# Layer 1's norm and quantisation computed in channel order instead of in token order

### Which function is being tuned?

```python
# layer 0: x = x + s * silu(ffn(xn)), ffn: 1024 -> 4096 (gelu) -> 1024, ternary weights
xn = _layernorm(x, axis=-1)                       # (x - m) / sqrt(v + 1e-5)
# bitlinear(xn, W, b):
w_scale = mean(abs(W)) + 1e-05
W_q = clip(round(W / w_scale), -1, 1) * w_scale
x_absmax = clip(max(abs(xn), axis=-1, keepdims=True), 1e-05, None)
s = 127 / x_absmax
x_q = clip(round(xn * s), -128, 127) / s
dt, b_t, c_t = ... einsum(x_q, W_q) + b ...       # then a recurrence over the tokens
g = silu(einsum(xn, w_ternary * scale))
x = x + s * g
```

### Which lines change?

The statistics are taken in channel order. A product of a matrix of 1/1024 with `X[g]` gives the mean of every token on all partitions. VectorE subtracts it chunk by chunk, ScalarE squares the difference and then takes its absolute value, TensorE sums the squares, and VectorE keeps a running maximum over the eight chunks. The one tile of maxima is transposed (four products), reduced, put on diagonals and spread to all partitions by a product. VectorE then subtracts the mean again, multiplies and rounds, chunk by chunk, and `l1` waits for each chunk. The absolute sums of layer 1's weights go half to ScalarE (before: a quarter).

```diff
         def act_abs(i):
-            return i % 4 == 3
+            return i % 2 == 1
...
# TensorE
                     for d in range(DC):
+                        if c == 0 and w == 0:
+                            e.wait_ge(s_q, g * DC + d + 1)
                         m = e.matmul(bank(w), l1q[4 * c + w][:, d * 128:(d + 1) * 128], src[:, d, :], start=(d == 0), stop=(d == DC - 1))
...
-            def ln2_at(g, p):
-                if 4 <= p < 8:
-                    tr_stat(g, p - 4)
-                if p >= 10 and (p - 10) % 4 == 0 and (p - 10) // 4 < TT:
-                    tr_norm(g, (p - 10) // 4)
-                if p >= 13 and (p - 13) % 4 == 0 and (p - 13) // 4 < TT:
-                    tr_back(g, (p - 13) // 4, False)
-                if p >= 16 and p % 4 == 0 and (p - 16) // 4 < TT:
-                    tr_back(g, (p - 16) // 4, True)
+            def ln2_at(g, p):
+                if p == 4:
                     e.wait_ge(s_t, (g + 1) * DC)
+                    for c in range(DC):
+                        e.wait_ge(s_cast, g * DC + c + 1)
+                        m = e.matmul(bank(4), oned[:], X[g][:, c, :], start=(c == 0), stop=(c == DC - 1))
+                    m.then_inc(s_mu, 1)
+                if 6 <= p < 14:
+                    c = p - 6
+                    e.matmul(bank(5), oned[:], sq2[c % 2][:], start=(c == 0), stop=(c == DC - 1))._wait_ge(s_sq2, g * DC + c + 1).then_inc(s_var, 1)
+                if p == 14:
+                    e.wait_ge(s_mx, DC * (g + 1))
+                    for tt in range(TT):
+                        m = e.matmul(ps[:, 3072 + 128 * tt:3072 + 128 * (tt + 1)], mxt[:, tt * 128:(tt + 1) * 128], identf[:], start=True, stop=True)
+                    m.then_inc(s_mxt, 1)
+                if p == 16:
+                    e.matmul(bank(7), onesf[:], dgt[:], start=True, stop=True)._wait_ge(s_dg, g + 1).then_inc(s_mxr, 1)
...
# VectorE
+            def centre(g, c):
...
+                e.tensor_sub(dB[c % 2][:], X[g][:, c, :], bank(4)).then_inc(s_dA2, 1)
+
+            def largest(g, c):
...
+                    e.tensor_max(mxt[:], mxt[:], src[:])._wait_ge(s_ab2, i + 1).then_inc(s_mx, 1)
...
+            def rows(g):
+                e.wait_ge(s_rs2, 2 * g + 2)
+                n = dv(e.tensor_mul(rrow[:], bank(7), rsr[:])._wait_ge(s_mxr, g + 1))
+                n = dv(e.tensor_scalar(rrow[:], rrow[:], 1e-5, 1.0 / 127.0, Alu.max, Alu.mult)._wait_ge(s_c, n))
...
+                n = dv(e.reciprocal(s1r[:], rrow[:])._wait_ge(s_c, n))
+                return dv(e.tensor_mul(s1r[:], s1r[:], rsr[:])._wait_ge(s_c, n))
+
+            def centre2(g, c):
+                e.tensor_sub(dB[c % 2][:], X[g][:, c, :], bank(4)).then_inc(s_dB, 1)
+
+            def quant(g, c, n):
...
+                e.tensor_mul(X[g][:, c, :], dB[c % 2][:], rsr[:]).then_inc(s_xn1, 1)
...
+                n = dv(e.tensor_mul(dB[c % 2][:], dB[c % 2][:], s1r[:]))
+                e.tensor_scalar(X[QS[g]][:, c, :], dB[c % 2][:], M23, M23, Alu.add, Alu.subtract)._wait_ge(s_c, n).then_inc(s_q, 1)
+
+            def ln2_at(g, p, n):
+                if 5 <= p < 13:
+                    centre(g, p - 5)
+                if 6 <= p < 14:
+                    largest(g, p - 6)
+                if p == 15:
+                    diags(g)
+                if p == 17:
+                    n = rows(g)
+                    centre2(g, 0)
+                if 18 <= p < 26:
+                    c = p - 18
+                    if c < DC - 1:
+                        if c:
+                            e.wait_ge(s_q, g * DC + c)
+                        centre2(g, c + 1)
+                    quant(g, c, n)
+                return n
...
# ScalarE
+            def moments(g, c):
+                i = g * DC + c
+                e.wait_ge(s_dA2, i + 1)
+                if c >= 2:
+                    e.wait_ge(s_var, i - 1)
+                e.activation(sq2[c % 2][:], dB[c % 2][:], Act.Square).then_inc(s_sq2, 1)
+                e.wait_ge(s_sq2, i + 1)
+                e.activation(dB[c % 2][:], dB[c % 2][:], Act.Abs).then_inc(s_ab2, 1)
+
             def rstd2(g):
...
+                e.activation(rsr[:], bank(5), Act.Ln, bias=c_eps)._wait_ge(s_var, DC * (g + 1)).then_inc(s_rs2, 1)
+                e.activation(rsr[:], rsr[:], Act.Exp, scale=-0.5)._wait_ge(s_rs2, 2 * g + 1).then_inc(s_rs2, 1)
...
             def ln2_at(g, p):
+                if 5 <= p < 13:
+                    moments(g, p - 5)
+                if p == 14:
+                    rstd2(g)
```

More of the change, by code:

```diff
@@ L62, in build_core @@
     c_identb = I("c_identb", [128, 128], BF16)
-    c_oned = I("c_oned", [128, N], BF16)
+    c_oned = I("c_oned", [128, 128], BF16)
     xnsp = nc.dram_tensor("xnspill", [128, DC, GW], BF16, kind="Internal").ap()
@@ L94, in build_core @@
         cbuf = (L["c0"], L["c1"])
-        x1n = (at("x1n0", YT, [128, D], F32), at("x1n1", YT + 4 * 2048, [128, D], F32))
-        xn1t = at("xn1tok", YT + 2 * 2048, [128, D], BF16)
-        qt = at("qtok", YT + 3 * 2048, [128, D], BF16)
+        dB = (L["z"], L["bu"])
+        sq2 = [at("sq2%d" % k, YT + 2 * 2048 + 1024 * k, [128, GW], BF16) for k in range(2)]
+        mxt, dgt, rsr, s1r = L["h"], L["ha"], L["c0"], L["c1"]
         xr = [at("xring%d" % k, YX + 2048 * k, [128, GW], F32) for k in range(3)]
@@ L105, in build_core @@
         owf = at("owf", YT + 6 * 2048, [N, D], F32)
-        dump2 = at("absdump2", YX + 5 * 2048, [128, D], BF16)
+        dump2 = at("absdump2", YX + 3 * 2048, [128, D], BF16)
         dump = at("absdump", YT + 6 * 2048, [128, 2048], BF16)
@@ L120, in build_core @@
         onesf = at("onesf", o + 768, [128, 128], F32)
[L121 to L130, removed]
+        oned = at("oned", o + 1280, [128, 128], BF16)
+        vp = at("vp", o + 1536, [128, 104], F32)
+        sm = at("sm", o + 1952, [128, 48], F32)
+        scl = at("scl", o + 2144, [128, 24], F32)
+        absc = at("absc", o + 2240, [128, 80], F32)
+        bst = at("bst", o + 2560, [128, 48], F32)
+        mv = at("mv", o + 2752, [128, 8], F32)
+        rs4 = at("rs4", o + 2784, [128, 8], F32)
+        amx = at("amx", o + 2816, [128, 8], F32)
         car = at("carry", HOLE + 512, [128, 24], F32)
@@ L174, in build_core @@
         s_o, s_t, s_x1, s_cast = sem("o_mm"), sem("ep_mul"), sem("ep_add"), sem("x1_bf")
[L175 to L178, removed]
+        s_mu, s_dA2, s_ab2, s_sq2, s_mx = sem("ln2_mean"), sem("ln2_centred"), sem("ln2_abs"), sem("ln2_square"), sem("ln2_max")
+        s_var, s_rs2, s_mxt, s_dg, s_mxr = sem("ln2_var"), sem("ln2_rstd"), sem("ln2_max_tr"), sem("ln2_max_diag"), sem("ln2_max_row")
+        s_dB, s_xn1, s_q = sem("ln2_centred_again"), sem("xn1_made"), sem("q_made")
         s_l1 = sem("l1_mm")
@@ L345, in _ @@
                     e.matmul(bank(kb + 1)[0:N, :], kvp[:, 512 + c * N:512 + (c + 1) * N], xs[n % 2][:], start=st, stop=sp)
-                    e.matmul(bank(kb + 2)[0:N, :], oned[:], xs[n % 2][:], start=st, stop=sp)
-                    e.matmul(bank(kb + 3)[0:N, :], oned[:], sqx[n % 2][:], start=st, stop=sp)._wait_ge(s_sq, n + 1).then_inc(s_kvm, 1)
+                    e.matmul(bank(kb + 2)[0:N, :], oned[:, 0:N], xs[n % 2][:], start=st, stop=sp)
+                    e.matmul(bank(kb + 3)[0:N, :], oned[:, 0:N], sqx[n % 2][:], start=st, stop=sp)._wait_ge(s_sq, n + 1).then_inc(s_kvm, 1)
             def scale(b, cols, k):
@@ L397, in l1 @@
                     for d in range(DC):
+                        if c == 0 and w == 0:
+                            e.wait_ge(s_q, g * DC + d + 1)
                         m = e.matmul(bank(w), l1q[4 * c + w][:, d * 128:(d + 1) * 128], src[:, d, :], start=(d == 0), stop=(d == DC - 1))
                     m.then_inc(s_l1, 1)
[L401 to L406, removed]
-                    e.wait_ge(s_t, (g + 1) * DC)
[L408 to L436, removed]
@@ L480, in _ @@
                 if g == 1:
-                    e.wait_ge(s_n2, 4)
-                    scale(4, scl[:, 2:5], 2)
+                    scale(3, scl[:, 2:5], 2)
                     e.wait_ge(s_scd, 3)
-                e.wait_ge(s_e3, 4 * g)
-                e.wait_ge(s_rrow, g)
                 e.wait_ge(s_gelu, (g + 1) * J)
@@ L495, in _ @@
                 ln2_at(G - 1, p)
-            e.wait_ge(s_e3, 4 * G)
-            e.wait_ge(s_rrow, G)
             for c in range(DC):
@@ L668, in l1_evac @@
                     e.wait_ge(s_alp, k)
-                e.wait_ge(s_rrow, g + 1)
                 e.scalar_tensor_tensor(L["z"][:], bank(0), wscl["dt"], rrow[:], Alu.mult, Alu.mult)._wait_ge(s_l1, 4 * k + 1).then_inc(s_z, 1)
@@ L714, in l1_tail @@
                 e.tensor_mul(cb[:], cb[:], L["gt"][:])._wait_ge(s_gate, k + 1).then_inc(s_y, 1)
[L716 to L719, removed]
-                if g:
-                    e.wait_ge(s_n2, 4 * g)
-                e.bn_aggr(mv[:, 2 * tt:2 * tt + 2], bst[:, 12 * tt:12 * tt + 12])._wait_ge(s_c, n).then_inc(s_bn2, 1)
@@ L724, in nmr2 @@
```

(135 more changed lines are left out.)

### What did one profiled run look like?

One profiled execution on the slowest core, in us unless ns is written; L12 is line 12 of the kernel. 1 busy time (PEld: TensorE's weight loads), 2 busy tenths in 40 slices (PEclk: granted clock), 3 DMA queues, 4 the chain that ended last, 5 costly groups with the idle time before them and its releaser, 6 DMA issues.

```text
span 1066.5 us, 11892 instructions; the slowest of 8 cores (1056.6 to 1066.5 us)
## 1 busy us (share of the span) xinstructions
PE 830.6 (78%) x3974; PEld 386.6 (36%) x3974; DVE 691.5 (65%) x1174; ACT 649.2 (61%) x829; POOL 95.0 (9%) x118
## 2 busy tenths in 40 slices
PE   2465669999688588768899999989999996467770
PEld 1432224443244233323354444435444442333220
DVE  5658669635565467776732589884238889539994
ACT  5778859756397475565477455457744455545651
POOL 0045200101100000100200001110000111000000
PEclk9999889999799899988999999999999999559785
DMA  8992189596766254776600044462003445202222
GB/s 256 343 339 87 60 247 324 165 303 224 204 218 210 94 143 98 150 122 122 109 20 1 1 30 44 48 64 54 1 1 19 43 59 60 30 1 12 28 21 20
DMA packets 31611, 116.61 MB, mean 109 GB/s; under 512 B 4352, under 2 KB 4608, under 8 KB 30272
## 3 DMA queue, kind: packets, MB, share of 16 engines
q1 hardware_dynamic: 21536, 88.58, 26.3%
q0 software_dynamic: 10016, 27.27, 20.2%
HBM read 98.01 MB, written 17.83 MB: 109 GB/s over the span
## 4 chain that ended last, share of the span: by engine, by line
PE 35%; issue 24%; ACT 15%; DVE 14%; DMA 8%; SPq 2%; POOL 1%; DVEq 0%; ACTq 0%; POOLq 0%
PE ps L362 15%; PE ps L398 12%; DMA stage<-l1p 4%; PE ps L460 3%; DMA stage<-w2p 3%; DMA w1f<-w1p 2%; ACT hq L896 2%; ACT stage L890 2%; ACT L917 2%; DVE l_c L675 1%; DVE l_c L710 1%; ACT absdump L825 1%; DVE l1q L640 1%; PE ps L372 1%; DVE l_ha L701 1%
## 5 line engine op out<-in xcount | busy, mean ns | idle before, releaser
L398 PE MATMUL ps<-xslot,l1q 128*128 128x512 bf16 x1024 | 252.2, 410 | 37.3 <-ACT l_gt L1024 18.6
L362 PE MATMUL ps<-xslot,w1q 128*128 128x512 bf16 x1024 | 244.8, 395 | 16.2 <-DVE w1q L635 8.4
L398 PEld LDWEIGHTS ps<-xslot,l1q 128*128 128x128 fp8e4 x1024 | 104.3, 104 | 180.3 <-issue 81.4
L372 PE MATMUL ps<-hq,w2q 128*128 128x512 bf16 x768 | 169.7, 379 | 0.0
L362 PEld LDWEIGHTS ps<-xslot,w1q 128*128 128x128 fp8e4 x1024 | 100.3, 101 | 138.3 <-issue 44.2
L896 ACT ACTIVATE hq<-ps,vp 128x512 bf16<-128x512 f32 x128 | 87.5, 693 | 75.8 <-PE ps L362 75.5
L372 PEld LDWEIGHTS ps<-hq,w2q 128*128 128x128 fp8e4 x768 | 75.2, 98 | 90.6
L1015 ACT ACTIVATE l_al<-l_al 128x512 f32<-128x512 f32 x32 | 20.2, 630 | 121.8 <-DVE l_al L682 121.8
L644 DVE TENSOR_REDUCE absc<-stage 128x1 f32<-128x1024 f32 x56 | 67.6, 1212 | 39.5 <-DMA stage<-l1p 29.3
L890 ACT ACTIVATE stage<-stage,scl 128x1024 int32<-128x1024 f32 x64 | 71.1, 1141 | 30.2 <-DMA stage<-w2p 17.7
L1058 POOL DMA_DIRECT2D outT<-l_c x32 | 28.2, 881 | 628.2 <-DVE l_c L714 628.2
(11 more groups left out here) (170 smaller groups left out, 1271.2 us busy)
## 6 DMA issues: line engine op xcount, KB each, us to landing
stage<-l1p SPq DMA_DIRECT2D x61, 512.0 KB, 5.0
stage<-w2p SPq DMA_DIRECT2D x58, 512.0 KB, 6.5
w1f<-w1p SPq DMA_DIRECT2D x8, 2048.0 KB, 40.0
outT<-l_c POOLq DMA_DIRECT2D x33, 256.0 KB, 6.8
xtile<-x SPq DMA_DIRECT2D x16, 512.0 KB, 14.4
xring<-xT POOLq DMA_DIRECT2D x27, 256.0 KB, 4.4
outT<-xring POOLq DMA_DIRECT2D x27, 256.0 KB, 6.1
xnspill<-xslot POOLq DMA_DIRECT2D x1, 1024.0 KB, 6.1
```

Of the source, the lines that this page charges most:

```text
L362: m = e.matmul(bank(b), w1q[p][:, c * 128:(c + 1) * 128], X[g][:, c, :], start=(c == 0), stop=(c == DC - 1))
L372: m = e.matmul(bank(b), w2q[j][:, c * 128:(c + 1) * 128], hq[j][:], start=(j == 0), stop=(j == J - 1))
L398: m = e.matmul(bank(w), l1q[4 * c + w][:, d * 128:(d + 1) * 128], src[:, d, :], start=(d == 0), stop=(d == DC - 1))
```

### How long did it take before?

| | |
|---|---|
| time, median of 3 runs (lowest to highest) | 1070.54 us (1065.59 to 1120.19) |
| the profiled execution | 1068.05 us, its span 1066.5 us |
| TensorE products busy | 830.6 us (78%) |
| VectorE busy | 691.5 us (65%) |
| ScalarE busy | 649.2 us (61%) |
| chain that ended last, by engine | TensorE 35%, issue 24%, ScalarE 15%, VectorE 14%, DMA 8% |
| granted TensorE clock, 8 cores | 0.912 to 0.925 |

### What did the forecast say?

TensorE was taken to set the pace where the change acts. +6 to 7 us in each of the third and fourth stage, +10 in the second and +3 in the last group summed to +26 on some 1068: 1093 us, range 1076 to 1112.

### Did it help?

Slower: a run takes 3.5% more time than it did.

The changed kernel takes 1104.9 us (median of 4 runs, 1101.94 to 1109.26) against 1070.12 us for the kernel before in the same comparison: 1.0346 times as long, 95% interval 1.0295 to 1.0398. In some executions of any of these kernels the cores of one die are granted a lower clock and take longer: the ratios leave these executions out, some medians contain them, and the stage times of the run with the square ahead of the GELU are those of the four cores of its other die.

The account below looks back on a forecast made before the run.

Parts of the forecast that it names:

- slower: Whole kernel: the changed kernel takes longer than before, chance 0.57, against 0.38 for within 2% and 0.05 for faster.
- Idle of about 1.5 us, eight times in each stage: Feed-forward blocks 6 to 13: TensorE waits for ScalarE's square, made after the GELU of the block just finished; 12 us a stage.
- Saved transposes, and +6 to +7 us net in each of these two stages: Third and fourth stage: about 8 us of products and 3 us of waits removed, 5 us of products and 12 us idle added.
- VectorE's 18 us more a group lie mostly where it has room: VectorE gains some 18 us a group, mostly under the second half of the stage, where it has room.
- About +10 us in the second stage: Second stage: ScalarE's absolute sums come between, and VectorE's late quantisation meets its remaining 1.21 us reductions; about +10 us.
- About +3 us for the last group: Last group, standing alone: new chain of 13 us moments, 9 maxima and rows, 22 quantisation partly under first products; about +3 us.
- The strongest way to the other side: Whole kernel: ScalarE runs ahead so the square waits cost little, and the saved transposes leave about 1066 us.

### Why was the prediction right, and where its terms were off?

A stage here is the 32 blocks of `ffn1` of one group of tokens, from its first product to the first product of `l1` behind it; the norm of the group before is made beside it. The last group's norm has no such blocks beside it and stands in the tail.

**The main cause** of the 34.8 us (1070.12 to 1104.9 us, 1.0346 times, interval 1.0295 to 1.0398) is a wait. In eight blocks of each of three stages TensorE stops for a square that ScalarE makes only after the GELU of the block which TensorE has just finished (14.8, 10.4 and 10.4 us of waits on the core read). With the square's product moved one block later, and nothing else, the kernel took 1071.3 us, 1.0006 times the kernel before. With ScalarE's square put ahead of the GELU, and TensorE untouched, it took 0.9954 times as long as before. Conversely, waits alone, put into the kernel before, cost 1.79% (1087.87 us). Without the waits the rest of the change about cancels out: with the product one block later the third and fourth stage took 5.1 and 3.9 us less than before the change, the tail 5.8 us more.

The direction and the mechanism were forecast: 1093 us, range 1076 to 1112, "slower" the likeliest. Term by term:

- *Idle of about 1.5 us, eight times in each stage.* Measured 1.30 us, eight times, 10.4 us in each of the third and fourth stage.
- *Saved transposes, and +6 to +7 us net in each of these two stages.* Measured +5.7 and +6.4 us (69.4 to 75.2 and 75.9). The saving was real: without the waits the two stages took 64.3 and 65.5 us, 4 to 5 less than before the change.
- *VectorE's 18 us more a group lie mostly where it has room.* Right for the third and fourth stage. VectorE's busy time in the fourth rose from 22.4 to 41.6 us, and when 5.5 us a group of it were left out again, both stages stayed at 75.2 and 75.9. There was little room left, though: VectorE's last operation ended at 806.84 us, the first product behind the stage began at 808.55.
- *About +10 us in the second stage.* Measured +15.3 (99.8 to 115.1): mis-sized. The forecast named two grounds, ScalarE's absolute sums between and VectorE's late quantisation meeting its own absolute sums. The waits on the square add up to 14.8 us in this stage on the core read, because three of the eight rise to 2.33 us and the first to 2.56, each where an absolute sum on ScalarE (1.06 us) lies between GELU and square. The ground not named is TensorE's clock: between the first and the last of these eight products it was granted 0.82 there (0.70 to 0.89 on the eight cores) and 1.00 in the fourth stage, three blocks took 3.06 to 3.39 us in place of 1.89, and this came to 4.3 us. Using the squares a block later brought the granted clock to 0.90 to 1.00 and took the stage back to 99.0, below where it had been. VectorE's part is smaller: leaving out its multiplications for the unquantised norm made the stage 4.0 us shorter, and putting the sums back to their former split did not shorten it (116.8).
- *About +3 us for the last group.* Measured +5.1 us: mis-sized. Of the three parts of the new chain, the moments took 14.8 us (forecast 13), maxima and rows 12.1 (forecast 9), the quantisation 20.8 (forecast 22). The second part contains a reciprocal over 512 values on each partition, for which the forecast has no price of its own; it took 3.35 us, where the other VectorE operations beside it take 0.43 to 0.69, and nothing hides it there. With a copy in its place the chain shrank by 2.93 us on every core, but the tail by only 1.7: TensorE's clock rose later in the products that followed (on one core a granted clock of 0.80 in 12 us and not 0.91), which took 1.4 us back there. Leaving out VectorE's multiplications for the unquantised norm, eight in a group, made the tail 6.8 us shorter.

The sum was therefore 9 us short (26 forecast, 34.8 measured), and the 1104.9 us lie inside the range, 12 us above the 1093 forecast. Little rests on errors that cancel: the two mis-sized terms were both too small, and only within the third and fourth stage did the idle (12 us forecast, 10.4 measured) and the saving (about 6 forecast, 4 to 5 measured) come out smaller together. The strongest way to the other side was named as ScalarE having the squares ready early and the transposes leaving about 1066 us: that is what the run with the square ahead of the GELU did (1064.48 to 1066.61 us). It did not happen in the change because the order of ScalarE's own instructions forbids it: in the fourth stage the input of the second chunk's square was ready at 745.27 us, and the square began at 751.37, behind the GELU that began at 750.78.

The Trainium skill, page "PSUM — Partial Sum Buffer", section "Engine vs sequencer instructions", states that ScalarE's and VectorE's queues are strictly first in, first out, and that products on TensorE start and complete in program order. The trace agrees: with 6 us between the input and the start, that square still began only 0.59 us after the start of the GELU that stands ahead of it in the program.

### What carries over to other kernels?

When small steps of one chain are interleaved with a main loop on several in-order engines, count for each hand-over how many blocks lie between the step that makes a value and the one that uses it, and which instruction of the main loop stands before the maker. A value that is made behind the work on the block just finished must not be used before the next block: one block of lag (1.73 us here, against a wait of 1.30 us), or the side step put ahead of the main one, took the time back to that of the kernel before. Where other work of 1.06 us lay between, in the second stage, one block of lag still left 2.6 to 5.8 us of such waits, of 14.5 to 15.4. Judge the extra load of an engine stage by stage: leaving out 5.5 us of VectorE's work a group gained nothing in the third and fourth stage, 4.0 us in the second and 6.8 us where the chain stood alone.

### What did the runs show of the hardware?

- The reciprocal on VectorE of 128x512 float values took 3.35 us, a copy of the same row 0.43 us: 7.9 times; a multiplication of two such rows took 0.69 us, so against that it was 4.8 times. The Trainium skill, page "VectorE: DVE Perf Modes", section "First, the fixed hardware budget", says that the reciprocal is an iterated divide with a repeat count of 8. The rows agree that it is several times as long, but no run here shows that this count is the reason.
- A gap of 1.30 us in every 3.41 did not lower TensorE's clock in the third and fourth stage: between the first and the last of the eight products with a square the granted clock was 1.00, a block between the gaps took 1.89 us as where no gap stood, and the granted clock of the whole fourth stage was 0.97, before 0.98. In the second stage, with gaps of 1.30 and 2.33 us, it was 0.82 in the same stretch. Whether the longer gaps lowered it there is not shown: the clock was already low ahead of them (the eight products of the mean, at 277.86, took 2.96 us in place of 1.89, at a granted clock of 0.64).
- In the last group, where one product of 0.59 us came every 2.65 us, TensorE was granted 0.50, and it began the run of products that followed at this lower of its two levels, 1.2 GHz (weight loads 0.43 us apart). How soon it rose to 2.4 GHz made a difference of 1.4 us between two kernels, and between cores of one kernel (11.1 to 11.2 us or 12.5 to 12.8 us between the first two uses of the products on VectorE).
